# Reordering the Householder step of an eigensolver on VectorE, with an earlier start of its matrix products

## What was changed

- The step's scalars are written otherwise. GpSimd takes the power -0.5 in place of 0.5, giving 1/s. VectorE forms from it the signed q, the denominator s + |lead|, one reciprocal of a single element, and the negated factor, in place of a reciprocal of four elements. The scale of the pair factor h moves to the end: h is a weighted sum over three rows (weights 1, 2q, q squared; two of them made on ScalarE) times the reciprocal twice.
- The Householder vector (line 383 on GpSimd, or line 433 on ScalarE for n of 1 and 2) is made on VectorE.
- For n = 1 and 2 the matrix product is finished ahead of the scalars, and its scaling (line 561) goes to GpSimd and ScalarE.
- For n = 1 two pairs of multiply and reduce become one fused instruction each.
- The unit row `PSE` gets a PSUM bank of its own. The matrix products (line 323) no longer wait for `ce_ready`, and at n = 4 and n = 3 the first 8 and 6 of them are issued ahead of the sum of line 315.
- h is computed by another form of instruction than line 586.

```diff
-        TT = m.urow[:].rearrange("p l n -> p (l n)")[:, 0:6 * N].rearrange("p (k t) -> p k t", t=6)
+        TT = m.urow[:].rearrange("p l n -> p (l n)").rearrange("p (k t) -> p k t", t=9)
...
-        vwp = ctx.enter_context(nc.psum_tensor("h_vwp", [2 * LAG, 2, N], F32))
+        unitp = ctx.enter_context(nc.psum_tensor("h_unitp", [P, N], F32))
+        vwp = ctx.enter_context(nc.psum_tensor("h_vwp", [P, N], F32))
...
-        PSE = axp[:, 64:64 + 2 * RIGHT]
+        PSE = unitp[:, 0:2 * RIGHT]
+        turned = lambda i, K: vwp[i * 2 * LAG:i * 2 * LAG + K]
...
+        NARROW = N - 2 * P
+        narrow = lambda k: k - NARROW + 1
+        AHEAD = {4: 8, 3: 6, 2: 0, 1: 0}
...
+                products = [(r, c, i) for r in range(c0, C) for c in range(c0, C) for i in range(3)]
+                def multiply(some):
+                    for r, c, i in some:
+                        t = nc.tensor.matmul(AX4[:, r, :], splits[version(k) % 2][i][:, c, r * P:(r + 1) * P],
+                                             XVb[:, c, 2 * XS + 1::68], start=(c == c0 and i == 0), stop=(c == C - 1 and i == 2))
+                    return t
+                def products_may_start():
+                    if j == switch(b):
+                        pe.wait_ge(split_done, C + OUTERS[b])
+                    pe.wait_ge(x_ready, k + 1)
+                    pe.wait_ge(e_ready, k + 1)
+                ahead = AHEAD[C - c0]
+                if ahead:
+                    products_may_start()
+                    multiply(products[:ahead])
                 pe.wait_ge(parts_ready, k + 1)
                 nc.tensor.matmul(PS1[:, lo:hi], m.ones[:], parts[:, lo:hi], start=True, stop=True).then_inc(sums_ready, 1)
-                if j == switch(b):
-                    pe.wait_ge(split_done, C + OUTERS[b])
-                pe.wait_ge(ce_ready, k + 1)
-                pe.wait_ge(x_ready, k + 1)
-                for r in range(c0, C):
-                    for c in range(c0, C):
-                        for i, part in enumerate(splits[version(k) % 2]):
-                            t = nc.tensor.matmul(AX4[:, r, :], part[:, c, r * P:(r + 1) * P], XVb[:, c, 2 * XS + 1::68],
-                                                 start=(c == c0 and i == 0), stop=(c == C - 1 and i == 2))
-                t.then_inc(ax_ready, 1)
+                if not ahead:
+                    products_may_start()
+                multiply(products[ahead:]).then_inc(ax_ready, 1)
...
-                g.tensor_tensor(root[:], TT[:, k, 4:5], halves[:], ALU.pow).then_inc(root_done, 1)
+                g.tensor_tensor(root[:], TT[:, k, 7:8], minus_half[:], ALU.pow).then_inc(root_done, 1)
                 pool.wait_ge(ce_ready, k + 1)
-                a_done = do.send(g.tensor_tensor(a[:, c0:], CX[:, 0, c0:], col_of(k)[:, c0:], ALU.add))
+                do(g.tensor_tensor(a[:, c0:], CX[:, 0, c0:], col_of(k)[:, c0:], ALU.add))
                 wide = [P, C - c0]
+                if k >= NARROW:
+                    pool.wait_ge(y_ready, k + 2)
+                    g.tensor_tensor(ym[:, c0:], y[:, c0:], column(m.below, k + 1)[:, c0:], ALU.mult).then_inc(ym_ready, 1)
                 pool.wait_ge(s_ready, k + 1)
-                if C - c0 > 2:
-                    es_done = do.send(g.tensor_tensor(es[:, c0:], XV[:, c0:, ES], TT[:, k, 3:4].broadcast_to(wide), ALU.mult))
-                do.reach(a_done)
-                sa_done = do.send(g.tensor_tensor(sa[:, c0:], a[:, c0:], TT[:, k, 3:4].broadcast_to(wide), ALU.mult))
-                if C - c0 > 2:
-                    do.reach(es_done)
-                    g.tensor_tensor(XV[:, c0:, vslot(k)], XV[:, c0:, XS], es[:, c0:], ALU.add).then_inc(v_ready, 1)
-                do.reach(sa_done)
+                do(g.tensor_tensor(sa[:, c0:], a[:, c0:], TT[:, k, 0:1].broadcast_to(wide), ALU.mult))
                 pool.wait_ge(y_ready, k + 2)
                 g.tensor_tensor(XV[:, c0:, gslot(k)], sa[:, c0:], y[:, c0:], ALU.add).then_inc(g_ready, 1)
...
-                if C - c0 <= 2:
-                    act.wait_ge(s_ready, k + 1)
-                    for c in range(c0, C):
-                        t = nc.scalar.activation(XV[:, c, vslot(k):vslot(k) + 1], XV[:, c, ES:ES + 1], ACT.Identity,
-                                                 scale=TT[:, k, 3:4], bias=XV[:, c, XS:XS + 1])
-                    t.then_inc(v_ready, 1)
+                act.wait_ge(q_ready, k + 1)
+                copy(TT[:, k, 5:6], TT[:, k, 3:4], scale=2.0)
+                nc.scalar.activation(TT[:, k, 6:7], TT[:, k, 3:4], ACT.Square).then_inc(weights_ready, 1)
+                if k >= NARROW:
+                    act.wait_ge(ym_ready, narrow(k))
+                    copy(zp[:, c0:], ym[:, c0:], scale=TT[:, k, 3:4]).then_inc(zp_ready, 1)
                 act.wait_ge(scalars_ready, k + 1)
-                copy(ntau[:], EE[:, k, 1:2], scale=-1.0).then_inc(ntau_ready, 1)
                 act.wait_ge(v_ready, k + 1)
                 act.wait_ge(ax_ready, k + 1)
                 act.wait_ge(dots_ready, k + 1)
                 unit(k + 1)
-                act.wait_ge(ntau_ready, k + 1)
-                copy(WV[:, c0:, gslot(k)], XV[:, c0:, vslot(k)], scale=ntau[:]).then_inc(other_ready, 1)
+                copy(WV[:, c0:, gslot(k)], XV[:, c0:, vslot(k)], scale=EE[:, k, 1:2]).then_inc(other_ready, 1)
...
+                if n == 1:
+                    v.tensor_tensor_reduce(tmpe[:, C - 1, lo:hi], WV[:, C - 1, lo:hi], PSE[:, lo:hi], 1.0, 0.0, ALU.mult,
+                                           ALU.add, CX[:, 0, C - 1:C]).then_inc(ce_ready, 1)
+                    return
...
+                size, lead_sum, inv, minus_tau = TT[:, k, 7:8], TT[:, k, 8:9], EE[:, k, 0:1], EE[:, k, 1:2]
+                q, one_q = TT[:, k, 3:4], TT[:, k, 2:4]
...
+                def product():
+                    ax_done = do.send(v.tensor_reduce(ax[:, c0:C], AX4[:, c0:C], AX.X, ALU.add))
+                    do.reach(ax_done)
+                    v.tensor_tensor(y[:, c0:C], ax[:, c0:C], CX[:, 1, c0:C], ALU.add).then_inc(y_ready, 1)
+                def scaled_product():
+                    dve.wait_ge(y_ready, k + 2)
+                    return do.send(v.scalar_tensor_tensor(zp[:, c0:C], y[:, c0:C], q, column(m.below, k + 1)[:, c0:C],
+                                                          ALU.mult, ALU.mult))
...
-                v.tensor_copy(TT[:, k, 4:6], PS1[:, XS:XS + 2]).then_inc(sums_copied, 1)
-                tmp_done = do.send(v.tensor_tensor(tmp[:, c0:C, lo:hi], WV[:, c0:C, lo:hi],
-                                                   PS1[:, lo:hi].unsqueeze(1).broadcast_to([P, n, L]), ALU.mult))
+                v.tensor_copy(TT[:, k, 7:9], PS1[:, XS:XS + 2]).then_inc(sums_copied, 1)
+                if n == 1:
+                    corr_done = do.send(v.tensor_tensor_reduce(tmp[:, C - 1, lo:hi], WV[:, C - 1, lo:hi], PS1[:, lo:hi], 1.0, 0.0,
+                                                               ALU.mult, ALU.add, CX[:, 1, C - 1:C]))
+                else:
+                    tmp_done = do.send(v.tensor_tensor(tmp[:, c0:C, lo:hi], WV[:, c0:C, lo:hi],
+                                                       PS1[:, lo:hi].unsqueeze(1).broadcast_to([P, n, L]), ALU.mult))
                 dve.wait_ge(ce_ready, k + 1)
                 v.tensor_tensor(P2[:, 0, c0:C, 1], XV[:, c0:C, ES], CX[:, 0, c0:C], ALU.mult)
-                if early:
+                dve.wait_ge(sums_copied, k + 1)
+                lead_done = do.send(v.tensor_scalar(lead[:].bitcast(I32), lead_sum.bitcast(I32), 2 ** 31 - 1, None,
+                                                    ALU.bitwise_and))
+                if n > 1:
+                    do.reach(tmp_done)
+                    corr_done = do.send(v.tensor_reduce(CX[:, 1, c0:C], tmp[:, c0:C, lo:hi], AX.X, ALU.add))
+                if n <= 2:
                     dots_from_ax(False)
-                do.reach(tmp_done)
-                corr_done = do.send(v.tensor_reduce(CX[:, 1, c0:C], tmp[:, c0:C, lo:hi], AX.X, ALU.add))
-                dots_from_corr(early)
-                if n == 3:
+                    dots_from_corr(True)
+                    product()
+                else:
+                    dots_from_corr(False)
+                    if n == 3:
+                        dots_from_ax(True)
+                dve.wait_ge(root_done, k + 1)
+                v.scalar_tensor_tensor(q.bitcast(I32), lead_sum.bitcast(I32), SIGN, root[:].bitcast(I32), ALU.bitwise_and,
+                                       ALU.bitwise_or).then_inc(q_ready, 1)
+                do.reach(lead_done)
+                den_done = do.send(v.scalar_tensor_tensor(den[:], size, root[:], lead[:], ALU.mult, ALU.add))
+                if n == 4:
                     dots_from_ax(True)
-                dve.wait_ge(root_done, k + 1)
-                v.scalar_tensor_tensor(TT[:, k, 3:4].bitcast(I32), TT[:, k, 5:6].bitcast(I32), SIGN, root[:].bitcast(I32),
```

(98 more changed lines are left out.)

31 lines of the change are left out of this document (14 added, 17 removed).

## The computation

```python
deg = jnp.sum(A, axis=0) + jnp.sum(A, axis=1) - jnp.diagonal(A)
d_inv_sqrt = jnp.where(deg > 0, jax.lax.rsqrt(deg), 0.0)
L_norm = d_inv_sqrt[:, None] * (jnp.diag(deg) - A) * d_inv_sqrt[None, :]
_, U = jnp.linalg.eigh(L_norm)
agg = jnp.einsum('mn,bnd->bmd', U.T, features)
```

## Baseline

| what | us |
|---|---|
| time, median of 3 runs | 3954.08 (3952.24 to 3954.78) |
| span of the profiled execution | 3953.5 |
| VectorE busy | 3100.6 (78%) |
| TensorE matmul busy | 2806.0 (71%) |
| GpSimd busy | 1241.9 (31%) |
| ScalarE busy | 893.8 (23%) |
| one step at n = 4, from the VectorE instruction at line 571 to the next one (405.40 to 409.79) | 4.39 |
| one step at n = 3, with part of the matrix update in it (923.96 to 928.65 at line 582) | 4.69 |
| one step at n = 2, with a split of the matrix in it (1503.62 to 1508.07) | 4.45 |
| one step at n = 1 (1840.29 to 1843.76) | 3.47 |

### Its profile

One profiled execution on the slowest core, in us unless ns is written; L12 is line 12 of the kernel. 1 busy time (PEld: TensorE's weight loads), 2 busy tenths in 40 slices (PEclk: granted clock), 3 DMA queues, 4 the chain that ended last, 5 costly groups with the idle time before them and its releaser, 6 DMA issues. The chain is left out here.

```text
span 3953.5 us, 75752 instructions
## 1 busy us (share of the span) xinstructions
PE 2806.0 (71%) x20425; PEld 2040.5 (52%) x20425; DVE 3100.6 (78%) x18007; ACT 893.8 (23%) x3824; POOL 1241.9 (31%) x5223
## 2 busy tenths in 40 slices
PE   5787787777776666665564658879799264669995
PEld 4666666666655545444444544545455143557533
DVE  7888888888888888888887888899899738973363
ACT  1222222222223333333331010111011002324303
POOL 3545555555555555555553111110000000001001
PEclk6555555555555555555555578989899677889967
DMA  1000000000000000000002000000000000000001
GB/s 63 2 2 2 2 2 2 2 2 2 2 2 2 1 1 2 1 1 1 1 1 91 1 1 1 1 1 1 0 1 1 0 0 0 0 0 1 1 0 43
DMA packets 23023, 23.89 MB, mean 6 GB/s; under 512 B 3024, under 2 KB 21328, under 8 KB 22096
## 3 DMA queue, kind: packets, MB, share of 16 engines
q1 hardware_dynamic: 22608, 19.17, 1.5%
HBM read 14.97 MB, written 4.19 MB: 5 GB/s over the span
## 5 line engine op out<-in xcount | busy, mean ns | idle before, releaser
L334 PE MATMUL h_sums<-h_P,ones 128*128 128x60 f32 (+3 forms) x1020 | 315.3, 404 | 244.8 <-DVE h_P L520 166.1
L342 PE MATMUL h_axp<-h_XV,ident 128*128 128x64 f32 x1018 | 337.5, 435 | 183.6 <-POOL h_XV L386 183.6
L804 PE MATMUL d_acc<-d_h,U 128*128 128x512 f32 x1024 | 464.2, 596 | 0.0
L315 PE MATMUL h_sums<-h_parts,ones 128*128 128x19 f32 (+2 forms) x1020 | 315.4, 399 | 189.0 <-DVE h_parts L473 167.4
L334 PEld LDWEIGHTS h_sums<-h_P,ones 128*128 128x128 f32 x1020 | 254.9, 310 | 305.4 <-issue 305.4
L323 PE MATMUL h_axp<-h_XV,x 128*128 128x4 bf16 x11514 | 388.4, 169 | 15.7 <-DVE h_CX L484 15.0
L315 PEld LDWEIGHTS h_sums<-h_parts,ones 128*128 128x128 f32 x1020 | 256.6, 312 | 274.8 <-DVE h_parts L473 234.9
L372 POOL TENSOR_TENSOR h_root<-urow,h_halves 128x1 f32<-128x1 f32 x510 | 277.1, 543 | 383.7 <-DVE urow L525 383.7
L342 PEld LDWEIGHTS h_axp<-h_XV,ident 128*128 128x128 f32 x1018 | 254.8, 311 | 266.4 <-DVE h_y L558 217.4
L323 PEld LDWEIGHTS h_axp<-h_XV,x 128*128 128x128 bf16 x11514 | 362.4, 105 | 32.7 <-DVE h_CX L484 23.7
L393 ACT ACTIVATE h_ntau<-h_EE 128x1 f32<-128x1 f32 x510 | 101.4, 199 | 846.1 <-DVE h_EE L556 838.2
(11 more groups left out here) (562 smaller groups left out, 6883.9 us busy)
## 6 DMA issues: line engine op xcount, KB each, us to landing
cut<-in_c_cut SPq DMA_DIRECT2D x1, 4608.0 KB, 14.3
x<-in_x SPq DMA_DIRECT2D x16, 256.0 KB, 4.5
out<-x SPq DMA_DIRECT2D x16, 256.0 KB, 2.2
adj<-in_adj SPq DMA_DIRECT2D x1, 1024.0 KB, 5.1
below<-in_c_below SPq DMA_DIRECT2D x1, 1024.0 KB, 7.4
neps<-in_c_neps SPq DMA_DIRECT2D x1, 1024.0 KB, 8.5
UT<-in_c_ramp SPq DMA_DIRECT2D x1, 1024.0 KB, 10.4
same<-in_c_same SPq DMA_DIRECT2D x1, 448.0 KB, 10.1
```

The lines of the kernel that those rows point to most:

```text
L315: nc.tensor.matmul(PS1[:, lo:hi], m.ones[:], parts[:, lo:hi], start=True, stop=True).then_inc(sums_ready, 1)
L334: nc.tensor.matmul(PS2[:, :, T1 * c0:], m.ones[:], P2[:, :, c0:, :].rearrange("p i c t -> p i (c t)"), start=True, stop=True).then_inc(pv_ ...
L342: nc.tensor.matmul(sides(PSE), m.ident[:, r:r + 1].broadcast_to([P, P]), sides(XV[:, cr, 0:2 * RIGHT]), start=True, stop=True).then_inc(ro ...
L804: i = nc.tensor.matmul(acc, m.mixT[:, c, r * P:(r + 1) * P], src[:, :, c, :], start=False, stop=(c == C - 1), skip_group_check=True)
```

## Timing with the edit

Change in run time: -1.6%.

| | us | ratio to before, 95% interval |
|---|---|---|
| before, median of 4 runs | 3954.43 (3952.24 to 3955.56) | |
| after, median of 4 runs | 3891.03 (3890.49 to 3894.62) | 0.9841 [0.9827, 0.9855] |

The account below looks back on a forecast made before the run. Delay per step of a serial 510-step loop was taken as the bound, with in-order VectorE nearly full. Terms 20 - 5 + 25 + 5 + 20 = 65 us saved gave 3889 us, range 3835 to 3950.

Parts of the forecast that it names:

- The early start of the products at n = 4: 8 of 48 products run before the partition sum, ending about 0.24 us earlier; 20 us saved over 128 steps.
- n = 3: Longer scalar and vector block before the next column costs 0.1 us in most steps, against update-step gains; 5 us lost.
- n = 2: Same scalar shortening as n = 1, partly eaten as dots and product delay the sign operation; 5 us saved.
- n = 1: Sign operation to weighted sum shortens from 1.02 to 0.8 us; 0.2 us in each of 126 steps, 25 us saved.
- h: Operation before the column's products, 268 to nearer 216 ns and moved; 0.04 us in each of 510 steps, 20 us saved.

## Looking back

### Why the forecast total was right, and what in it was not

The forecast was 3889 us, from a sum of 65 us saved; 3891.03 us was measured, 63.4 us saved. The total is right and the path to it is only partly so. In what follows n is the number of 128-row chunks that are left, and a plain step is one with no part of the matrix update in or near it. The forecast gave 20, -5, 5 and 25 us to n = 4, 3, 2 and 1 and 20 us to the operation h (the factor of the new pair) in all steps. With h shared out evenly that is 25, 0, 10 and 30 us. Measured were 21.0, -12.9, 23.5 and 35.9 us, 67.4 in the whole loop. No width came out as forecast by the mechanism named for it alone: gains were larger than forecast and a cost that the sum did not have took the difference away. That the totals agree within 2 us is luck.

**Main cause.** The time was won at n = 2 and 1, 59.4 of the 67.4 us by which the 510-step loop got shorter. There VectorE finishes the matrix product (a row sum and an addition) ahead of the sign operation, the first one that needs GpSimd's root, and the masked scaling of the product is done by GpSimd and ScalarE. At n = 1 it takes 0.76 us from the sign operation to the weighted sum of the dots, before 1.02 us. With these two things put back at n = 2 and 1, and all else of the change kept, the kernel took 3964.6 us, 73.6 us more, and nothing of the gain was left: VectorE stood idle for 0.28 us ahead of the sign operation at n = 1, and the stretch behind it took 1.13 us. With the scaling alone put back on VectorE it took 3917.06 us, 26.0 us more.

It is not that fewer operations are left in that stretch than in the kernel before. Both have six there, since the change puts three others in (the Householder vector, a scaled column and the negated factor); with the product and its scaling put back it is nine. The six of before took longer because two of them started 0.25 and 0.24 us behind the one in front (lines 556 and 561); no two of the six are more than 0.16 us apart now. The room ahead of the sign operation was not all there either: before, VectorE stood idle there for 0.12 us at n = 1 (1842.62 to 1842.74), and one of the two fused instructions stands there now. What the fused instructions bring by themselves was not tested.

**The early start of the products at n = 4** was forecast as 0.24 us a step on TensorE, of which four more VectorE operations would take back 0.1 to 0.15 us, and some 0.3 us in the steps that hold matrix updates: 20 us in all. The plain steps got shorter by 0.27 us (4.391 to 4.119), more than forecast: in the median plain step it took 1.05 us from the dots to the weighted sum and 1.03 before, so the added operations were nearly covered by the wait for the dots' sum on TensorE, and from the weighted sum to the column operation it took 0.26 us where it took 0.34 before. Fewer waits stand in front of that operation now, but taking three of them away in the kernel before gave back only 0.03 us there, so what shortened that stretch stays open. The steps with matrix updates won 0.26 us each (12.8 us in 49), near the forecast. With the early start undone the kernel took 3914.86 us, 23.8 us more, and n = 4 alone 25.5 us more in the trace. All steps of n = 4 together won only 21.0 us, since the next point took 11.5 us back there.

**What the sum left out: the turn.** Once in 16 steps the gathered vectors are turned (transposed) for the matrix update. The change moved both turned tiles into one PSUM bank and made the second by an f32 matmul with the identity in place of a transpose. The diff shows it, and the forecast gave it no term. The step that holds the turn got longer by 1.64, 1.51, 0.82 and 0.43 us at n = 4, 3, 2, 1, which over 7, 8, 8 and 8 blocks is 33.5 us. With this one line alone changed in the kernel before, these steps grew by 29.5 us (1.26, 1.11, 0.87 and 0.61 us each); the step behind them at n = 4 got 3.9 us shorter in all, and the kernel took 3979.35 us, 23.9 us more than before. So the line explains the growth at n = 2 and 1 and all but 6 us of it at n = 4 and 3. Those are not the products that now stand ahead of the sum behind the turn, or hardly: with the early start undone the step kept its length at n = 4 (6.642 us for 6.619) and got 0.16 us shorter at n = 3, 1.3 us in all. The rest stays open. Taking the one line's 23.9 us off, a change without it would have saved some 87 us; that is an estimate, and it was not tried.

**n = 3** was forecast to lose 5 us, through the longer block of scalar operations in front of the next column, 0.1 us in most steps. It lost 12.9 us. The steps with the turn lost 12.1 us (8 blocks of 1.51 us), the plain steps 0.07 us each (5 us in 72), and the steps with matrix updates won 4.1 us. The longer block is there: in the median plain step the weighted sum starts 1.96 us behind the copy of the sums, before 1.85. But the column operation follows it 0.23 us later in place of 0.32, so all but 0.03 us is given back. The larger part of the plain loss has another cause: with the products no longer ahead of the sum over the partitions, a plain step took 3.814 us, the length before (3.809), although the weighted sum was as late (1.97). The six products wait for GpSimd's last part of the column and hold the sum back, 0.38 us behind the parts in place of 0.28.

**n = 2** was forecast to win 5 us, since the dots and the product in front of the sign operation delay it. It won 23.5. The delay is there but small: counted from the copy of the sums, the sign operation starts at 0.89 us in the median plain step, before at 0.81; the weighted sum then starts at 1.65, before at 1.83. The forecast had the delay right in kind and too large. **n = 1** was forecast to win 25 us and won 35.9. The stretch that it named came out near its estimate (0.76 us for 0.8). Both hold part of the next term.

**h** was forecast to save 0.04 us in each of 510 steps, 20 us. With the old form of instruction put back the kernel took 3903.73 us, so the form is worth 12.7 us: 0.05 us at n = 2 and 1, 0.03 at n = 4 and nothing at n = 3, where the sum over the partitions follows GpSimd and not VectorE. The place of h took part of that back at n = 4: from the column operation to the column's products it takes 0.35 us at n = 4 and 3, before 0.36, and 0.31 and 0.32 at n = 2 and 1, before 0.36. So the term is right for the narrow half of the steps; in the wide half nearly nothing of it arrived.

### What to carry to other kernels

In a serial loop through several engines, count the time from the instruction that waits for another engine to the one that the other engine waits for, and put ahead of the waiting instruction what is already ready: here VectorE's busy time rose by 4 us and the time fell by 63. Read a diff of a hot step also for what it does once in a block: one changed line that ran in 31 of 510 steps took back about a quarter of what the rest had won (23.9 of an estimated 87 us). Issuing work ahead of a critical instruction on the same engine pays only where that work is itself critical: 8 products ahead of the sum over the partitions won 0.20 us a plain step with four chunks left, 6 ahead cost 0.06 us with three.

### What the runs showed of the hardware

- An ordinary f32 matmul with the identity (a weight tile of 32 columns, 128 moving columns) took two instructions per chunk and the f32 transpose one; each of either lasts 421 ns in the mean, and a group of four chunks took 1.92 against 1.06 us at the lower clock, 1.2 GHz. The Trainium skill, page "TensorE: Matmul & The Clock Gate", section Terms, says that the array's transpose mode on trn2 is four times faster for FP32; the trace agrees that it is faster, but by 1.8 for the group, and here the measurement decides. The Trainium skill, page "TensorEngine Tiling (Array Packing)", section Restrictions, lists transpose mode for FP32 input among what column tiling disables; that bears on a second tile at partitions 32 to 63, and no run here shows it.
- Three waits that were met long before cost 0.06 to 0.07 us a step at n = 1, 2 and 3 and 0.11 us at n = 4 when moved from in front of the column operation to ahead of the wait for TensorE's sum of the dots, 25.4 us in all. At n = 4 VectorE stood idle there for 0.20 us already, and the waits still cost most; why stays open. The Trainium skill, page "VectorE: DVE Perf Modes", section "The DRAIN you can't avoid", measured eight copies in 13.88 us with a semaphore behind each as without. Those are larger operations; among the operations of 128x1 to 128x40 here the waits in that place are not free.
- What the 128x1 operation for the scaled product cost is nearer to the time it holds the queue than to its duration: it lasts 0.21 us, the next one starts 0.13 us behind it, and its place in the queue cost 0.09 us a step at n = 1. For h, a tensor_scalar with two scalars from SBUF lasts 273 ns and a scalar_tensor_tensor with one scalar and one tensor 219 ns on the same values, and the next operation starts 0.19 us behind the first form and 0.14 us behind the second.
